# Copies asked for nine tiles ahead, the third weight tile loaded by SyncE, GpSimd's lead grown every two tiles, excitation operands rounded after tiles 8 and 9

## The chip, the cores and the metric

The kernel runs on all 8 cores of one Trainium2 chip, the batch of 2048 rows split into 256 rows a core. The cores do the same work on their own rows and never wait for each other. The time of a run is the device time of the slowest core, in microseconds (us).

## What is computed

```python
x = (emb - bn_mean) * jax.lax.rsqrt(bn_var + BN_EPS) * bn_weight + bn_bias
V0 = x.reshape(x.shape[0], F_FIELDS, E)            # 40 fields of 8
Z = V0.mean(axis=-1)
A = jax.nn.relu(jax.nn.relu(Z @ se_w1.T) @ se_w2.T)
Vse = V0 * A[:, :, None]
# _bilinear_all: t = V @ w_bl per field, then t[:, i] * V[:, j] for the 780 pairs i < j
p = jnp.concatenate([_bilinear_all(Vse, w_bl), _bilinear_all(V0, w_bl)], axis=1)
h = jax.nn.relu(p.reshape(p.shape[0], -1) @ d_w1.T + d_b1)   # 12480 -> 1024
h = jax.nn.relu(h @ d_w2.T + d_b2)                           # 1024 -> 512
return jax.nn.sigmoid(h @ d_w3.T + d_b3)
```

Nearly all the work is the first dense layer, 12480 features by 1024, in float32.

## The kernel before

The 12480 features are cut into 98 tiles (NT = 98) of 128 rows. A "cross" tile multiplies two groups of eight fields with one rotated by c, a "within" tile pairs fields of one group. Tiles 0 to 46 are phase 0 (the fields as normalized), tiles 47 to 97 phase 1 (the fields gated by the excitation). For each tile n these engines work in their own order, and semaphores tie them:

- DVE multiplies two operand tiles into `praw` (`product(n)`, L583 and for special tiles L555, L563, L571). It is one tile ahead of the rest of DVE's work.
- ACT rounds the weights, `round_w(n)`: `whi` from `wraw` (L428), and the feature, `round_feature(n)`: `phi` from `praw` (L441). DVE takes the remainders: `wlo` (L587, `split_w`) and `plo` (L601, `split_feature`).
- PE adds whi·phi (L796), wlo·phi (L799) and whi·plo (L802) into four banks, 12 matmuls a tile, for the two halves of the batch (bt) one after the other. `whi` and `wlo` have four buffers, so `round_w(n)` waits until PE is through with tile n - 4.
- The 512 KB of weights of a tile come into one of six `wraw` buffers. SyncE (SP) loads tile 0 in two halves (L358) and tile 1 (L359), GpSimd (POOL) loads tile 2 and all later ones (L416): tile 2 when tile 0's second half has landed, a later tile n when `wlo` of tile n - ahead is done, with ahead = min(6, 3 + n // 4).

Beside this runs, in the first tiles, the set-up: parts of x arrive on SP's queue in four loads (L352: blocks 0, 1, 2 and then 3 and 4 together, the last called x3 below), DVE centres them (L633), ACT or DVE normalizes them (L460). ACT also writes a table turned by half (`turn_half`, L453, two copies after each of tiles 3 to 6), and, after `round_feature(5)`, the operands of the excitation: the second squeeze weight rounded twice (L499) and the squeezed vector rounded twice (L502). DVE makes their remainders after tile 6 (L611, L613), PE multiplies them (`excite`, L748) after its tile 12, and DVE gates the phase-1 tables after tiles 13 to 15.

SP copies the shifted operands from chip memory to chip memory: `load_twice` (L312, once `whi` of tile 3 is done), `load_left` (L323, 4 copies for each of 13 shifted rotations, the first used by tile 11), `load_within` (L334, up to 8 copies a tile, the first used by tile 16). It asks for them in the order of the tiles. All that holds it back is the ring: four `left` and six `within` buffers. On the same queue and in the same order stand the tables of phase 1, the biases, and eight loads of the second layer's weights (L400), the last of them behind the copies for tile 80; ACT needs all eight after tile 76 (W2_STEP).

Of the kernel before, what the change touches and what calls it, by code (L numbers as in the profile page):

```python
# [76 lines left out]
NT = len(TILES)  # L77
# [16 lines left out]
W_RAW = 6  # L94
# [14 lines left out]

COPIES_AT = 4  # L110

SQUEEZE_AT, EXCITE_AT = 4, 12


def build():
# [26 lines left out]
    def sem(name):  # L142
        return ctx.enter_context(nc.semaphore(name))
# [87 lines left out]
    within_in = [sem(f"within_in{s}") for s in range(WITHIN_RING)]  # L231
    w_in = [sem(f"w_in{s}") for s in range(W_RAW)]
    w_first = [sem(f"w_first{half}") for half in range(HALVES)]
    w_second = sem("w_second")
    w_half = sem("w_half")
    w_lo_half = sem("w_lo_half")
    products, p_hi, p_lo = sem("products"), sem("p_hi"), sem("p_lo")
# [24 lines left out]
    def left_slot(ph, c):  # L262
        return shifted.index((ph, c)) % LEFT_RING
# [5 lines left out]
    def within_slot(n):  # L269
        return withins.index(n) % WITHIN_RING  # L270
# [27 lines left out]
    with ctx, nc.Block() as block:  # L298

        @block.sync  # L300
        def _(sp):
            def load_right():

                for blk in range(NATURAL, len(BLOCKS)):
                    for h, g in enumerate(BLOCKS[blk]):
                        sp.dma_start(v_tab[h * HALF:(h + 1) * HALF, 1, blk, :],
                                     group_rows(v_tab, 1, g, 0, HALF)).then_inc(right_in, 16)

            def load_twice(ph):
                for copy in range(2):  # L310
                    for odd in range(2):
                        sp.dma_start(t_twice[copy * HALF:(copy + 1) * HALF, ph, :, odd, :],  # L312
                                     t_tab[odd * HALF:(odd + 1) * HALF, ph, 0:2, :]).then_inc(twice_in[ph], 16)

            def load_left(ph, c):
                slot, signal = left_slot(ph, c), left_in[left_slot(ph, c)]
                at = shifted.index((ph, c))
                if at >= LEFT_RING:

                    sp.wait_ge(products, crosses[shifted[at - LEFT_RING]][-1] + 1)  # L320
                for h, g, j, n in LEFT_RUNS:
                    src = t_twice[c * EMB:c * EMB + HALF, ph, g // 2, g % 2, :]
                    sp.dma_start(left[h * HALF:(h + 1) * HALF, slot, j:j + n, :],  # L323
                                 src.unsqueeze(1).to_broadcast([HALF, n, NB])).then_inc(signal, 16)

            def load_within(n):
                slot, at, tile = within_slot(n), withins.index(n), TILES[n]
                signal = within_in[slot]
                if at >= WITHIN_RING:

                    sp.wait_ge(products, withins[at - WITHIN_RING] + 1)

                def move(side, p0, rows, ph, g, r0):
                    sp.dma_start(within[p0:p0 + rows, slot, side, :],  # L334
                                 group_rows((t_tab, v_tab)[side], ph, g, r0, rows)).then_inc(signal, 16)

                if tile[0] == "step":
                    straight = HALF - EMB * tile[1]
                    for h, (ph, g) in enumerate(tile[2]):
                        move(0, h * HALF, straight, ph, g, 0)  # L340
                        move(0, h * HALF + straight, HALF - straight, ph, g, 0)
                        move(1, h * HALF, straight, ph, g, HALF - straight)
                        move(1, h * HALF + straight, HALF - straight, ph, g, straight)
                else:
                    quarters = [(tile[1], g) for g in range(4)] if tile[0] == "four" else [(ph, 4) for ph in range(PHASES)]
                    for q, (ph, g) in enumerate(quarters):
                        move(0, q * HALF // 2, HALF // 2, ph, g, 0)
                        move(1, q * HALF // 2, HALF // 2, ph, g, HALF // 2)

            def load_x(part):  # L350
                blks = X_PARTS[part]
                sp.dma_start(v_tab[:, 0, blks, :], x_rows[:, blks, :]).then_inc(x_in[part], 16)  # L352

            load_x(0)
            load_x(1)
            for half in range(HALVES):
                cols = slice(half * BANK, (half + 1) * BANK)
                sp.dma_start(wraw[:, 0, cols], w1[0][:, cols]).then_inc(w_first[half], 16)  # L358
            sp.dma_start(wraw[:, 1, :], w1[1]).then_inc(w_second, 16)  # L359
            load_x(2)  # L360
            load_x(3)

            sp.dma_start(se2[:], se2_cols).then_inc(se_in, 16)
            sp.wait_ge(t_ready, 2)

            sp.wait_ge(w_hi, COPIES_AT)
            load_twice(0)
            sp.wait_ge(twice_in[0], 64)
            load_left(0, 1)

            sp.wait_ge(t_ready, NATURAL)
            sp.wait_ge(v_ready[0], 1)
            sp.wait_ge(v_ready[1], 1)
            sp.wait_ge(v_ready[2], 1)
            for n, tile in enumerate(TILES):
                if tile[0] != "cross":
                    if n in withins:
                        load_within(n)
                elif crosses[tile[1], tile[2]][0] == n:
                    _, ph, c, _, _ = tile  # L380
                    if (ph, c) == (1, 1):
                        sp.wait_ge(twice_in[1], 64)
                    if (ph, c) in shifted and (ph, c) != (0, 1):
                        load_left(ph, c)
                    at = rotations.index((ph, c))
                    if (ph, c) == (0, ROT - 2):

                        sp.wait_ge(gated, 2 * NATURAL)
                        load_right()
                        load_twice(1)  # L390
                    if (ph, c) == (1, 0):

                        sp.dma_start(ident[:], identity).then_inc(ident_in, 16)
                        sp.dma_start(b1s[:], b1.to_broadcast([P, HID1])).then_inc(tail_in, 16)
                        sp.dma_start(b2s[:], b2.to_broadcast([P, HID2])).then_inc(tail_in, 16)
                        sp.dma_start(w3s[:], w3.to_broadcast([P, HID2])).then_inc(tail_in, 16)
                        sp.dma_start(b3s[:], b3.to_broadcast([P, 1])).then_inc(tail_in, 16)
                    if W2_ROTATION <= at < W2_ROTATION + KT2:
                        k = at - W2_ROTATION
                        sp.dma_start(w2raw[:, k, :], w2[:, k, :]).then_inc(w2_in, 16)  # L400
            sp.wait_ge(y_ready, 1)
            sp.dma_start(out.rearrange("b p o -> b (p o)"), y_row[:]).then_inc(out_done, 16)
            sp.wait_ge(out_done, 16)

        @block.gpsimd
        def _(pool):
            nc.gpsimd.memset(ones[:].bitcast(f32), 1.0).then_inc(b2_cleared, 1)
            nc.gpsimd.memset(b2_parts[:].bitcast(f32), 0.0).then_inc(b2_cleared, 1)
            for n in range(2, NT):
                if n == 2:  # L410

                    pool.wait_ge(w_first[1], 16)
                ahead = min(W_RAW, 3 + n // 4)
                if n >= ahead:
                    pool.wait_ge(w_lo, n - ahead + 1)
                pool.dma_start(wraw[:, n % W_RAW, :], w1[n]).then_inc(w_in[n % W_RAW], 16)  # L416

        @block.scalar
        def _(act):
            def round_w(n):  # L420
                if n == 1:
                    act.wait_ge(w_second, 16)
                else:
                    act.wait_ge(w_in[n % W_RAW], 16 * (n // W_RAW + (n % W_RAW > 1)))
                if n >= W_RING:

                    act.wait_ge(tile_done, n - W_RING + 1)
                nc.scalar.activation(whi[:, n % W_RING, :], wraw[:, n % W_RAW, :], ACT.Copy).then_inc(w_hi, 1)  # L428
# [51 lines left out]
            for n in range(2, NT):  # L480
# [10 lines left out]
                    turn_half(1, n - 5)  # L491
                if n == 7:
                    copy_t(2)
                if n == SQUEEZE_AT + 1:

                    act.wait_ge(parts_cleared, 2)
                    act.wait_ge(se_in, 16)
                    for at in (FIRST, SECOND):
                        nc.scalar.activation(se2_parts[at:at + RED, :], se2[:], ACT.Copy).then_inc(squeeze_hi, 1)  # L499
                    act.wait_ge(squeeze_done, 1)  # L500
                    for at in (FIRST, THIRD):
                        nc.scalar.activation(squeezed_parts[at:at + RED, :], squeezed[:], ACT.Copy).then_inc(squeeze_hi, 1)  # L502
# [23 lines left out]
        def _(dve):  # L526
# [157 lines left out]
            for n in range(1, NT):  # L684
# [8 lines left out]
                    centre(3)  # L693
                if n == SQUEEZE_AT:
                    squeeze()
                if n == SQUEEZE_AT + 2:
                    split_squeeze()
                if EXCITE_AT < n <= EXCITE_AT + NATURAL:
                    gate(n - EXCITE_AT - 1)
# [277 lines left out]
```

## Time and profile before

| | us |
|---|---|
| median of 3 runs (lowest, highest) | 298.22 (298.02, 298.31) |
| the profiled execution, its own time | 298.5 |
| span of its slowest core, number 5 | 296.9 |
| spans of its eight cores | 293.9 to 296.9 |
| PE busy | 290.3 |
| DVE busy | 209.1 |
| ACT busy | 153.0 |
| POOL busy | 51.5 |

A span runs from a core's first instruction to its last. In a timeline, a row gives start, duration, engine, line, what is written and read, the number of instructions merged, and in brackets how long the engine stood idle before and what it waited for. PE rows are pipelined, so a row's duration overlaps the next.

### The profile page before, as it was taken

The page shows a single profiled execution, that of the slowest core. Times are in us where ns is not written, and L with a number is a line of the kernel's source. Part 1 is how long each engine was busy: PE and PEld are TensorE (multiplying, and loading weights), DVE is VectorE, ACT ScalarE, POOL GpSimd, SP SyncE. Part 2 cuts the span into 40 slices and gives each one's busy share as a digit, 9 for nine tenths or more (in the row PEclk, how much of TensorE's full clock was granted, in tenths as well). Part 3 has the DMA queues.
Part 4 walks back from the last instruction along what each step waited for, and adds up shares of the span by engine and source line. Part 5 has one row for each costly group of instructions (what it writes and reads, how often), then busy time and mean ns, then how long its engine had stood idle before and what let it go on. Part 6 is the DMA issues. An engine that isn't in the chain of part 4 may idle for free.

```text
span 296.9 us, 5197 instructions; the slowest of 8 cores (293.9 to 296.9 us)
## 1 busy us (share of the span) xinstructions
PE 290.3 (98%) x1295; PEld 235.6 (79%) x1295; DVE 209.1 (70%) x359; ACT 153.0 (52%) x236; POOL 51.5 (17%) x102
## 2 busy tenths in 40 slices
PE   7799999999999999999999999999999999999996
PEld 2478788888888888888888888888888888888885
DVE  4566996996676667667767677667699967775342
ACT  3569664565544554554455544554776565443110
POOL 0212221222211221222122221221122122100000
PEclk9999999999999999999999999999999999999999
DMA  5489899999999989999879996967955655600000
GB/s 156 158 269 248 267 309 298 263 269 321 295 288 326 337 274 290 305 309 292 268 223 264 282 311 181 278 215 219 267 177 205 209 172 195 210 0 0 2 1 0
DMA packets 30122, 66.44 MB, mean 224 GB/s; under 512 B 4743, under 2 KB 15886, under 8 KB 30094
## 3 DMA queue, kind: packets, MB, share of 16 engines
q0 software_dynamic: 13824, 50.34, 54.3%
q1 hardware_dynamic: 16126, 15.68, 20.1%
q8 instruction: 12, 0.20, 0.3%
q14 instruction: 16, 0.13, 0.2%
q10 hardware_dynamic: 144, 0.09, 0.1%
HBM read 55.34 MB, written 0.00 MB: 186 GB/s over the span
## 4 chain that ended last, share of the span: by engine, by line
PE 89%; DMA 5%; ACT 3%; issue 2%; DVE 1%; SPq 0%; ACTq 0%; DVEq 0%; POOLq 0%
PE bank L799 28%; PE bank L802 27%; PE bank L796 27%; DMA wraw<-w 5%; PE bank L830 1%; PE bank L832 1%; PE bank L831 1%; ACT whi L428 1%; ACT h L453 1%; PE bank L821 1%; DVE wlo L587 0%; ACT phi L441 0%; DVE wlo L593 0%; PE bank L791 0%; PE bank L790 0%
## 5 line engine op out<-in xcount | busy, mean ns | idle before, releaser
L587 DVE TENSOR_TENSOR wlo<-wraw,whi 128x1024 fp32r<-128x1024 f32 x97 | 118.8, 1225 | 61.5 <-ACT whi L428 61.3
L428 ACT ACTIVATE whi<-wraw 128x1024 fp32r<-128x1024 f32 x97 | 102.7, 1059 | 98.4 <-PE bank L802 95.1
L799 PE MATMUL bank<-wlo,phi 128*128 128x512 f32 x380 | 117.2, 390 | 0.3 <-DVE wlo L587 0.3
L796 PE MATMUL bank<-whi,phi 128*128 128x512 f32 x380 | 117.4, 390 | 0.0
L802 PE MATMUL bank<-whi,plo 128*128 128x512 f32 x380 | 117.0, 389 | 0.0
L416 POOL DMA_DIRECT2D wraw<-w x96 | 50.8, 530 | 204.7 <-DVE wlo L587 193.8
L799 PEld LDWEIGHTS bank<-wlo,phi 128*128 128x128 f32 x380 | 71.2, 188 | 15.8 <-issue 1.1
L796 PEld LDWEIGHTS bank<-whi,phi 128*128 128x128 f32 x380 | 71.0, 188 | 15.8 <-issue 1.3
L802 PEld LDWEIGHTS bank<-whi,plo 128*128 128x128 f32 x380 | 71.3, 188 | 14.8
L441 ACT ACTIVATE phi<-praw 128x256 fp32r<-128x256 f32 (+1 forms) x98 | 39.5, 403 | 14.3 <-DVE praw L583 10.4
L601 DVE TENSOR_TENSOR plo<-praw,phi 128x256 fp32r<-128x256 f32 x97 | 40.7, 419 | 0.0
L583 DVE TENSOR_TENSOR praw<-left,v_tab 128x256 f32<-128x256 f32 x65 | 27.2, 419 | 0.0
L520 ACT ACTIVATE h1hi<-bank 128x512 fp32r<-128x512 f32 x4 | 2.2, 596 | 12.6 <-PE bank L821 12.6
L848 PE MATMUL bank<-idle 128*128 128x512 bf16 (+1 forms) x15 | 6.0, 591 | 1.9 <-DVE idle L625 1.9
L830 PE MATMUL bank<-w2hi,h1hi 128*128 128x256 f32 (+1 forms) x24 | 7.8, 325 | 0.0
L832 PE MATMUL bank<-w2hi,h1lo 128*128 128x256 f32 (+1 forms) x24 | 7.7, 319 | 0.0
L831 PE MATMUL bank<-w2lo,h1hi 128*128 128x256 f32 (+1 forms) x24 | 7.6, 318 | 0.0
L583 DVE TENSOR_TENSOR praw<-within 128x256 f32<-128x256 f32 (+1 forms) x17 | 7.1, 419 | 0.0
L719 DVE SCALAR_TENSOR_TENSOR h1lo<-bank,h1hi 128x512 fp32r<-128x512 f32 x4 | 2.6, 686 | 5.7 <-ACT h1hi L520 5.7
L848 PEld LDWEIGHTS bank<-idle 128*128 128x128 bf16 x15 | 2.1, 145 | 5.2 <-issue 5.1
L703 DVE TENSOR_TENSOR w2lo<-w2raw,w2hi 128x512 fp32r<-128x512 f32 x8 | 5.5, 684 | 0.0
L716 DVE TENSOR_TENSOR h<-bank,b1s 128x512 f32<-128x512 f32 x4 | 2.6, 686 | 3.4 <-PE bank L792 3.4
(87 smaller groups left out, 85.5 us busy)
## 6 DMA issues: line engine op xcount, KB each, us to landing
wraw<-w POOLq DMA_DIRECT2D x96, 512.0 KB, 6.9
left<-t_twice SPq DMA_DIRECT2D x26, 128.0 KB, 5.9
w2raw<-w SPq DMA_DIRECT2D x8, 256.0 KB, 10.2
left<-t_twice SPq DMA_DIRECT2D x26, 64.0 KB, 5.9
t_twice<-t_tab SPq DMA_DIRECT2D x8, 128.0 KB, 8.8
within<-t_tab SPq DMA_DIRECT2D x10, 56.0 KB
within<-v_tab SPq DMA_DIRECT2D x10, 56.0 KB
wraw<-w SPq DMA_DIRECT2D x2, 256.0 KB, 8.2
```

The costliest lines, as they stand in the source:

```text
L416: pool.dma_start(wraw[:, n % W_RAW, :], w1[n]).then_inc(w_in[n % W_RAW], 16)
L428: nc.scalar.activation(whi[:, n % W_RING, :], wraw[:, n % W_RAW, :], ACT.Copy).then_inc(w_hi, 1)
L441: nc.scalar.activation(phi[0:rows, n % P_RING, :], praw[0:rows, n % P_RING, :], ACT.Copy).then_inc(p_hi, 1)
L583: nc.vector.tensor_tensor(praw[0:rows, n % P_RING, :], a, b, ALU.mult).then_inc(products, 1)
L587: nc.vector.tensor_tensor(wlo[:, n % W_RING, :], wraw[:, n % W_RAW, :], whi[:, n % W_RING, :].bitcast(f32), ALU.subtract).then_inc(w_lo, 1)
L601: nc.vector.tensor_tensor(dst, praw[0:rows, slot, :], phi[0:rows, slot, :].bitcast(f32), ALU.subtract).then_inc(p_lo, 1)
L796: nc.tensor.matmul(h1_bank(bt, h), whole, w[0][h], start=False, stop=False)
L799: nc.tensor.matmul(h1_bank(bt, h), whole, w[1][h], start=False, stop=False)
L802: last = nc.tensor.matmul(h1_bank(bt, h), lo, w[0][h], start=False, stop=False)
L830: nc.tensor.matmul(dst, hi, w2hi[:, k, cols], start=k == 0 and not last_columns(bt, part), stop=False)
L831: nc.tensor.matmul(dst, hi, w2lo[:, k, cols], start=False, stop=False)
L832: last = nc.tensor.matmul(dst, lo, w2hi[:, k, cols], start=False, stop=k == KT2 - 1)
```

## The change

Four edits. SP loads the weights of tile 2 too, behind x's block 2 and ahead of its last part. GpSimd begins at tile 3, with ahead = min(6, 2 + n // 2). SP asks for the copies of tile n only once `product(n - 10)` is done (products >= n - 9). ACT rounds the two excitation operands after tiles 8 and 9, not both after tile 5, and DVE takes the remainders after tile 10, not 6.

```diff
+LEAD = 9
-SQUEEZE_AT, EXCITE_AT = 4, 12
+SQUEEZE_AT, ROUND_AT, EXCITE_AT = 4, 8, 12
...
+            def keep_pace(n):
+                if n > LEAD:
+                    sp.wait_ge(products, n - LEAD)
+
             def load_left(ph, c):
+                keep_pace(crosses[ph, c][0])
...
             def load_within(n):
+                keep_pace(n)
...
             load_x(2)
+            sp.dma_start(wraw[:, 2, :], w1[2]).then_inc(w_third, 16)
             load_x(3)
...
-            for n in range(2, NT):
-                if n == 2:
-
-                    pool.wait_ge(w_first[1], 16)
-                ahead = min(W_RAW, 3 + n // 4)
+            for n in range(3, NT):
+                ahead = min(W_RAW, 2 + n // 2)
                 if n >= ahead:
                     pool.wait_ge(w_lo, n - ahead + 1)
...
-                if n == SQUEEZE_AT + 1:
-
+                if n == ROUND_AT:
                     act.wait_ge(parts_cleared, 2)
                     act.wait_ge(se_in, 16)
                     for at in (FIRST, SECOND):
                         nc.scalar.activation(se2_parts[at:at + RED, :], se2[:], ACT.Copy).then_inc(squeeze_hi, 1)
+                if n == ROUND_AT + 1:
                     act.wait_ge(squeeze_done, 1)
                     for at in (FIRST, THIRD):
                         nc.scalar.activation(squeezed_parts[at:at + RED, :], squeezed[:], ACT.Copy).then_inc(squeeze_hi, 1)
...
-                if n == SQUEEZE_AT + 2:
+                if n == ROUND_AT + 2:
                     split_squeeze()
```

On ACT, from `round_w(5)` to `round_feature(7)` and its copy of a table, the order before is this (`h` is the half-turned table, `se_parts` and `squeezed_parts` the excitation operands):

```order
L428 ACTIVATE whi<-wraw 128x1024
L441 ACTIVATE phi<-praw 128x256
L453 ACTIVATE h<-t_tab 32x256 x2
L499 ACTIVATE se_parts<-se 5x384 x2
L502 ACTIVATE squeezed_parts<-squeezed 5x256 x2
L428 ACTIVATE whi<-wraw 128x1024
L441 ACTIVATE phi<-praw 128x256
L453 ACTIVATE h<-t_tab 32x256 x2
L428 ACTIVATE whi<-wraw 128x1024
L441 ACTIVATE phi<-praw 128x256
L445 ACTIVATE t_tab<-bank 128x256
```

On ACT after the change, the same engine from `round_w(6)` to `round_w(10)`, with its new line numbers:

```order
L436 ACTIVATE whi<-wraw 128x1024
L449 ACTIVATE phi<-praw 128x256
L461 ACTIVATE h<-t_tab 32x256 x2
L436 ACTIVATE whi<-wraw 128x1024
L449 ACTIVATE phi<-praw 128x256
L453 ACTIVATE t_tab<-bank 128x256
L436 ACTIVATE whi<-wraw 128x1024
L449 ACTIVATE phi<-praw 128x256
L506 ACTIVATE se_parts<-se 5x384 x2
L436 ACTIVATE whi<-wraw 128x1024
L449 ACTIVATE phi<-praw 128x256
L510 ACTIVATE squeezed_parts<-squeezed 5x256 x2
```

The four small copies that stood between `round_feature(5)` and `round_w(6)` now stand behind `round_feature(8)` and `round_feature(9)`, two and two.

On SP's queue, at the start of the program after the change (`v_tab` takes x, `wraw` weights, `se` the second squeeze weight):

```order
L362 DMA v_tab<-x_rows 128x256 x2
L368 DMA wraw<-w 128x512 x2
L369 DMA wraw<-w 128x1024
L362 DMA v_tab<-x_rows 128x256
L371 DMA wraw<-w 128x1024
L362 DMA v_tab<-x_rows 128x512
L374 DMA se<-se_cols 5x384
```

The row L371 is new on this queue; the last part of x and the squeeze weight now stand behind it.

## Rows read from the trace of the kernel before

**Rows 1.** The page: its first line, and the engines' busy time.

```profile
span 296.9 us, 5197 instructions; the slowest of 8 cores (293.9 to 296.9 us)
...
PE 290.3 (98%) x1295; PEld 235.6 (79%) x1295; DVE 209.1 (70%) x359; ACT 153.0 (52%) x236; POOL 51.5 (17%) x102
```

**Rows 2.** Spans and granted clock of two of the eight cores.

```profile
core 0: 296.6 us, clock 1.000
...
core 6: 293.9 us, clock 1.000
```

**Rows 3.** Timeline of core 5, 26 to 31 us: ACT, DVE and PE around tile 6.

```profile
26.38 1.07 ACT L499 ACTIVATE se_parts<-se 5x384 fp32r<-5x384 f32 x2
...
28.36 1.06 ACT L428 ACTIVATE whi<-wraw 128x1024 fp32r<-128x1024 f32 x1
...
29.52 1.23 DVE L587 TENSOR_TENSOR wlo<-wraw,whi 128x1024 fp32r<-128x1024 f32 x1 [2.35 <-ACT whi L428]
...
29.87 0.70 PE L796 MATMUL bank<-whi,phi 128*128 128x512 f32 x2
...
30.89 0.70 PE L799 MATMUL bank<-wlo,phi 128*128 128x512 f32 x2 [0.32 <-DVE wlo L587]
```

**Rows 4.** PE's timeline of core 6: first matmuls of tiles 1, 7 and 8.

```profile
12.92 0.73 PE L796 MATMUL bank<-whi,phi 128*128 128x512 f32 x2
...
30.55 0.61 PE L796 MATMUL bank<-whi,phi 128*128 128x512 f32 x2
...
33.27 0.61 PE L796 MATMUL bank<-whi,phi 128*128 128x512 f32 x2
```

**Rows 5.** PE's timeline of core 5: first matmuls of tiles 1 and 8.

```profile
14.77 0.50 PE L796 MATMUL bank<-whi,phi 128*128 128x512 f32 x1
...
36.24 0.61 PE L796 MATMUL bank<-whi,phi 128*128 128x512 f32 x2
```

**Rows 6.** Core 0: PE's first matmul of tile 1; ACT's rounding of tile 4.

```profile
12.59 0.72 PE L796 MATMUL bank<-whi,phi 128*128 128x512 f32 x2
...
21.11 1.06 ACT L428 ACTIVATE whi<-wraw 128x1024 fp32r<-128x1024 f32 x1 [1.96 <-DMA wraw<-w]
```

**Rows 7.** Timeline of core 5: ACT's rounding of tile 9, and DVE's `product(11)`.

```profile
35.27 1.04 ACT L428 ACTIVATE whi<-wraw 128x1024 fp32r<-128x1024 f32 x1
...
41.45 0.42 DVE L583 TENSOR_TENSOR praw<-left,v_tab 128x256 f32<-128x256 f32 x1
```

**Rows 8.** Core 5 by stretches: PE, PEld, DVE, ACT, POOL busy, clock, DMA share, GB/s.

```profile
11.00:12.00 1.00, 0.67 (x3) 0.59 (x4) 1.00 (x3) 0.60 (x2) 0.60 (x1) 1.00 0.06 25
...
13.00:14.00 1.00, 1.00 (x6) 0.75 (x4) 0.97 (x4) 0.69 (x3) 0.93 (x2) 1.00 0.96 324
...
15.00:16.00 1.00, 1.00 (x5) 0.82 (x5) 1.00 (x4) 0.78 (x1) 0.41 (x1) 1.00 0.86 53
```

**Rows 9.** Core 5, SP's loads issued at 2.9 to 4.6 us: size, us to landing.

```profile
wraw<-w SPq DMA_DIRECT2D x1, 512.0 KB, 9.1
...
v_tab<-x_rows SPq DMA_DIRECT2D x1, 256.0 KB, 9.1
```

**Rows 10.** Timeline of core 5: what follows x3's landing, and PE's tile 2.

```profile
15.28 0.41 DVE L633 TENSOR_SCALAR v_tab<-v_tab,head 128x256 f32<-128x256 f32 x1
...
16.68 0.40 ACT L441 ACTIVATE phi<-praw 128x256 fp32r<-128x256 f32 x1
...
18.68 0.74 PE L796 MATMUL bank<-whi,phi 128*128 128x512 f32 x2
```

**Rows 11.** Core 5, SP's copies: first `left`, then landing times of all left and w2raw.

```profile
31.63 2.56 SPq L323 DMA_DIRECT2D left<-t_twice  x4
...
DMA to landing us min/median/max: 2.6/5.9/13.3
...
DMA to landing us min/median/max: 6.5/10.2/16.8
```

**Rows 12.** Timeline of core 5, ACT: the first rounding of the second layer's weights.

```profile
214.10 0.62 ACT L510 ACTIVATE w2hi<-w2raw 128x512 fp32r<-128x512 f32 x1
```

More of the change, by code:

```diff
@@ L233, in build @@
     w_first = [sem(f"w_first{half}") for half in range(HALVES)]
-    w_second = sem("w_second")
+    w_second, w_third = sem("w_second"), sem("w_third")
     w_half = sem("w_half")
@@ L420, in round_w @@
             def round_w(n):
-                if n == 1:
-                    act.wait_ge(w_second, 16)
+                if n in (1, 2):
+                    act.wait_ge((w_second, w_third)[n - 1], 16)
                 else:
-                    act.wait_ge(w_in[n % W_RAW], 16 * (n // W_RAW + (n % W_RAW > 1)))
+                    act.wait_ge(w_in[n % W_RAW], 16 * (n // W_RAW + (n % W_RAW > 2)))
                 if n >= W_RING:
```

## The prediction

> **What bounds the kernel now.** I read the page first: PE is busy 290.3 of the 296.9 us of core 5, the slowest [rows 1]. The chain of waits says the same, PE from about 30 us to 280. So an edit can only pay ahead of tile 10 or so, or cost by making PE wait later. The second view was the spans of the cores: 293.9 us on core 6 and 296.6 on core 0, both at full clock [rows 2]. The time is that of the slowest core, so I asked where the cores differ.
>
> The timeline of PE tells it. On core 6, tile 1 begins at 12.92 and tiles 7 and 8 at 30.55 and 33.27 [rows 4]: a tile is 2.72 us, and PE never waits after tile 1. From there to the end it takes 293.9 - 12.92 = 281.0 us. That is the floor for what follows tile 1, since the matmuls are untouched. On core 5 the same stretch is 296.9 - 14.77 = 282.1, on core 0 it is 296.6 - 12.59 = 284.0 [rows 1, 2, 5, 6]. So, against the floor, core 5 loses 1.1 us and core 0 3.0 us; the rest of their difference is when tile 1 starts. Core 5's loss can be placed: its tile 8 starts 36.24 - 33.27 = 2.97 us behind core 6's, its tile 1 only 1.85 behind [rows 4, 5]. The 1.12 us are lost between these tiles.
>
> The rows there name the work [rows 3]. ACT comes to its excitation copies at 26.38, spends to 28.33 on them, and only then rounds the weights of tile 6 (28.36). DVE had waited 2.35 us for that, makes `wlo` of tile 6 from 29.52 to 30.75, and PE, which had begun the tile at 29.87, waits for it at 30.89. ACT is the busy engine of this stage. Core 6 has the same copies, but its ACT came to them earlier relative to PE and the delay was absorbed.
>
> **The excitation copies, moved.** They take 28.36 - 26.38 = 1.98 us between `round_feature(5)` and `round_w(6)`. Without them `round_w(6)` starts at about 26.38 on core 5 and ends at 27.44; `wlo` follows, 27.5 to 28.7. PE could begin tile 6 five tiles and the set-up matmuls after tile 1: 29.87 less the 0.18 it came late, 29.69, and wants `wlo` about 0.9 later, 30.6. It is there with 1.9 us to spare. ACT's next rounding (tile 7) moves from 30.63 to about 28.7 with it. So the wait is gone, and core 5 gains its 1.1 us.
>
> What the copies delay in their new place: two after `round_feature(8)` (1.07 us) push back `round_w(9)`, two after `round_feature(9)` (0.85) push back `round_w(10)`. PE starts tile 9 some 2.7 us after the 36.24 of tile 8, so at 39.0 [rows 5, 7]. Had nothing else moved, `round_w(9)` would go from 35.27 to about 36.4 and end at 37.4, `wlo` be ready at 38.7, against a need at about 39.9. With the stage before running 1.9 us earlier on ACT and PE only 1.1, more room is left. I cost it at nothing. DVE's two remainders (about 1 us) go from tile 6, where DVE was late, to tile 10; PE's excitation comes after tile 12, at least 4 us later. Without this cover the cost is the 1.1 us of a copy pair.
>
> **Tile 2's weights on SP.** One issue of 0.43 us (as SP's others) goes ahead of the last x part, and its 512 KB ahead of that part's 256. What it gives: core 5's DMA engines moved 25 GB/s, share 0.06, between 11 and 12 us [rows 8], so the transfer fills a hole; and GpSimd's first transfer is then tile 3's, which no longer shares with tile 2's. On core 0 ACT waited 1.96 us for tile 4's weights [rows 6]; such waits are where core 0 loses most of what core 5 does not. I expect part of it to go: between none and the whole of 3.0 - 1.1 = 1.9 us on core 0. It does not touch the slowest core's sum, since core 5 shows no PE loss there.
>
> What it may cost: the last x part. It was issued at 3.9 on core 5 and landed 9.1 us later, at 13.0 [rows 9]. What follows it is a chain: DVE centres it (0.41), ACT normalizes it and rounds feature 2, from 15.28 to 16.68 + 0.40 = 17.08, of which some 0.4 is ACT's wait in between, so 1.4 us of work. PE wants feature 2 at 18.68 [rows 10]. So this part may land as late as 17.28, 4.3 us later than it did. 524 KB take 1.6 us at 324 GB/s and 9.9 at 53, the two ends of the rows [rows 8]. The first is likeliest, since the queue was draining into idle engines; then nothing is lost. The slow rate would cost 9.9 - 4.3 = 5.6 us.
>
> The first weights are ahead of tile 2's on SP's queue, and on core 5 the two loads issued at 2.9 and 3.9 landed at 12.0 and 13.0, in the order asked [rows 9]. The Trainium skill ("DMA: Bandwidth & Descriptors", HWDGE ordering) says that on each DMA engine the descriptors of a queue are consumed in ring order; this trace agrees. By that rule tile 2's weights cannot hold up tile 0's or 1's, but do hold up the last x part, which speaks against this edit.
>
> **GpSimd's lead.** Tiles 3, 4 and 5 are asked for at the same semaphore counts as before; tile 6 to 11 one tile earlier, from 12 on the same. PE never waited for a weight after tile 5 on any core, so this gives nothing by itself. It makes the queue deeper while SP's `t_twice` and first `left` copies run. Those were issued at 31.63 to 34.19 with about 6 us to land, and `product(11)` read them at 41.45 [rows 11, 7]. After the change PE begins tile 11 about 43.4 (1.1 us earlier), so the copies may land at 42.5: some 2 us of slack. GpSimd's weights were under way before the change too while these copies ran, so I take zero; the upper bound, if the landing took the largest of the rows, 13.3 instead of 5.9, is 5 us.
>
> **Nine tiles of pace.** 9 tiles are 24.5 us. Copies for a rotation wait behind up to 8 of a within tile: some 6 us of issuing, then 2.6 for four `left`, and at most 13.3 to land [rows 11]: 21.9. It holds, and before 34 us the wait is met at once. The tightest is the last load of the second layer's weights, behind tile 80's copies: asked for after 8 + 4 copies from products >= 70. That count comes about seven tiles, 19 us, before ACT needs it at 214.10 [rows 12], so near 194; the load goes out near 203.5 and lands 6.5 to 16.8 us later [rows 11], between 210 and 220. At the median (213.7) ACT does not wait; at the worst it waits 6 us, but it rounds each tile's weights four tiles ahead of PE (10.9 us), so PE still need not. Zero.
>
> **Sum.** The profiled execution took 298.5 us, 1.6 over its span. Core 5 goes to 14.77 + 281.0 = 295.8, every other core to at most that by its own tile 1. So 297.4 for an execution like this one. The median of the runs is 0.3 below the profiled one: 297.1. Where in another execution core 5's first weights are not late, the slowest is a core like 0, which gains 1.1 to 3.0. I say 297.0.
>
> **Rivals.**
> (a) The wait is gone but half of it comes back, from ACT still being the busy engine on a core whose weights for tile 4 come late: core 0's `round_w(4)` at 21.11 leads to tile 6's `wlo` just in time or 0.5 late. 297.8, no measurable change or little.
> (b) The start moves: eight cores ask for 512 KB more in the first microseconds and the slowest core's tile 0 weights, already 2 us late on core 5, come 1.1 us later. 298.2, no change. Against it: tile 2's load stood there before, 7 us later, and the order of the queue.
> (c) Slower: the last x part stalls DVE and ACT at tile 2. It decides from a landing 4.3 us late, and makes the kernel slower by over 0.6 from 6.0 us late (87 GB/s for tile 2's weights). At 70 GB/s, nearer the 53 of the rows, it is 7.5 late: 3.2 lost, 1.1 gained, 300.3. For it: that rate came just when weights of the same kind were under way. Against it: it came with GpSimd's transfers in flight, not in the hole before.
> (d) More: core 5's late start is not in the median runs, and the rest gains what core 0 can, 296.0.
>
> **How the numbers follow.** The forecast, with a range of its own from 296.5 to 297.6, has 0.58, (a) 0.13, (b) 0.10, (c) 0.10, (d) 0.09. The range 295.9 to 298.5 leaves out (c) and the tails. Runs of this kernel can tell some 0.2%, 0.6 us, from no change. Faster by more than that (below 297.6): 0.58 + 0.09 and a third of (a), with some of (b) lost to it, 0.72. Within: 0.17. Slower: 0.11.
>
> **What would show it.** In the profile after: `round_w(6)` directly behind the half-turn copies, DVE's wait for it below 1 us, no PE wait in tiles 6 to 8 on any core, and tile 1 to end 281.0 to 281.3 us on each. ACT without waits for tile 2's weights; DVE at L633 (new number 641) without a wait for x. SP with many short waits for `products`. I am wrong if tile 1 begins later than 14.8 on the slowest core, if PE waits between tiles 2 and 5, or if a wait for `left`, `within` or the second layer's weights shows at PE.

## The result, and the profile after

The changed kernel takes 301.57 us (median of 4 runs, 300.53 to 302.12) against 298.12 for the kernel before: ratio 1.011, 95% interval 1.0091 to 1.013. It is slower, on the other side of the forecast and outside its range. The medians, spreads and ratios given for the experiments leave out executions in which the cores of one die ran at a lower granted clock, and those more than 1.5% above the fastest of the same kernel. In the profiled execution (301.43 us) the cores spread from 294.0 to 299.9 us.

The view of the cores shows where to look. Core 0 became faster than it was [rows 2], core 6 slower by 6 us, and four cores have a mean granted clock below full:

```profile
core 0: 294.0 us, clock 1.000
...
core 5: 299.3 us, clock 0.994
core 6: 299.9 us, clock 0.994
core 7: 297.9 us, clock 0.994
```

The part of the change that the prediction was built on worked. On core 6, ACT now goes from `round_feature(5)` over the half-turn copies straight to `round_w(6)`; the excitation copies of [rows 3] are gone from there:

```profile
23.54 0.40 ACT L449 ACTIVATE phi<-praw 128x256 fp32r<-128x256 f32 x1
23.97 0.86 ACT L461 ACTIVATE h<-t_tab 32x256 f32<-32x256 f32 x2
24.85 1.06 ACT L436 ACTIVATE whi<-wraw 128x1024 fp32r<-128x1024 f32 x1
```

And on PE of core 5 the wait of [rows 3] is gone. From the first matmul of tile 1 to that of tile 9 it is 36.32 - 13.23 = 23.09 us; the floor is 33.27 - 12.92 + 2.72 = 23.07 [rows 4]. Its tile 1 starts at 13.23, not at the 14.77 of [rows 5].

```profile
13.23 0.72 PE L804 MATMUL bank<-whi,phi 128*128 128x512 f32 x2
...
36.32 0.61 PE L804 MATMUL bank<-whi,phi 128*128 128x512 f32 x2
```

What it lost, it lost at tile 11. In the waits of core 6 stand three rows that the kernel before does not have in this size:

```profile
DVE praw L591 <- DMA left<-t_twice: 5.2, 1, 5.2
...
PE bank L804 <- ACT phi L449: 2.6, 1, 2.6
...
PE bank L807 <- DVE wlo L595: 1.3, 2, 1.0
```

The timeline of core 6 puts them in order:

```profile
43.41 0.43 DVE L591 TENSOR_TENSOR praw<-left,v_tab 128x256 f32<-128x256 f32 x1 [5.18 <-DMA left<-t_twice]
43.87 0.55 DVE L619 TENSOR_TENSOR se_parts<-se,se_parts 5x384 fp32r<-5x384 f32 x1
43.99 0.42 ACT L449 ACTIVATE phi<-praw 128x256 fp32r<-128x256 f32 x1 [5.83 <-DVE praw L591]
...
44.45 0.41 DVE L621 TENSOR_TENSOR squeezed_parts<-squeezed,squeezed_parts 5x256 fp32r<-5x256 f32 x1
44.55 0.70 PE L804 MATMUL bank<-whi,phi 128*128 128x512 f32 x2 [2.60 <-ACT phi L449]
44.90 1.23 DVE L595 TENSOR_TENSOR wlo<-wraw,whi 128x1024 fp32r<-128x1024 f32 x1
...
46.27 1.19 PE L807 MATMUL bank<-wlo,phi 128*128 128x512 f32 x2 [1.02 <-DVE wlo L595]
```

`product(11)` is the first to read a shifted copy. DVE was ready for it at 38.23 and could start it at 43.41. PE had work until 41.95, so 2.6 of the 5.2 us were hidden and 2.6 were not. Then a second wait follows: DVE does the two excitation remainders (L619, L621) behind the late product and ahead of `wlo` of tile 11, and PE waits 1.02 us more. And PE's clock falls, as the stretches of core 6 show (PEclk is the third number from the end):

```profile
40.00:44.00 4.00, 1.96 (x9) 1.30 (x7) 0.56 (x2) 0.01 (x1) 0.00 (x0) 1.00 0.72 202
...
46.00:49.00 3.00, 2.73 (x7) 2.18 (x8) 3.00 (x7) 1.62 (x3) 1.05 (x2) 0.50 0.43 98
49.00:52.00 3.00, 3.00 (x14) 2.45 (x13) 1.40 (x3) 2.48 (x4) 0.54 (x2) 0.93 0.74 259
```

0.50 is 1.2 GHz where 2.4 is full. What this costs is an estimate from a comparison of cores. Core 5 takes 299.3 - 13.23 = 286.07 us after the start of tile 1, 5.1 over the floor of 281.0; its two waits at tile 11 are 1.91 + 1.02 = 2.9, so 2.1 are left. Core 1, with waits of 0.48 + 1.02 and its clock at full, is 2.1 over the floor, so 0.6 are left beyond its waits. The difference, 1.5 us, is what went with the fallen clock. Cores 2 and 7, whose clock fell too, have 2.2 and 2.1 us beyond their waits, cores 3 and 4, at full clock, 0.5 and 0.6.

Why the copy came late is on SyncE's queue. `left` reads `t_twice`, and SP waits until `t_twice` has landed. Core 6 before, and core 6 after:

```profile
SPq L368 <- DMA t_twice<-t_tab: 7.3, 1, 7.3
```

```profile
SPq L379 <- DMA t_twice<-t_tab: 12.5, 1, 12.5
```

The DMA view over the same wait, from the issue of `t_twice` to its landing, says what moved meanwhile. Core 6 before, 17.0 to 27.1 us (packets, MB, share of 16 engines):

```profile
q0 software_dynamic: 625, 2.29, 76.6%
q1 hardware_dynamic: 576, 0.52, 18.9%
```

Core 6 after, 18.6 to 34.2 us:

```profile
q0 software_dynamic: 1143, 4.16, 88.9%
q1 hardware_dynamic: 576, 0.52, 12.5%
```

The same 0.52 MB of copies (q1) took 15.6 us instead of 10.1, and GpSimd's weights (q0) moved 4.16 MB beside them instead of 2.29. Per microsecond that is 0.27 MB of weights against 0.23, and 0.033 MB of copies against 0.051. `left` was then issued at 34.26, not 27.14; its own landing, 3.2 to 7.0 us, was no slower.

### The profile page after: what moved, and what is told of

Same layout as the page of the kernel before. It is cut to its first block, busy times and chain, and to the rows that moved or that the text cites. A ratio compares the mean times of both kernels' runs of the same rounds, so it can differ in the third digit from the quotient of the medians.

```text
span 299.9 us, 5226 instructions; the slowest of 8 cores (294.0 to 299.9 us)
## 1 busy us (share of the span) xinstructions
PE 290.8 (97%) x1295; PEld 236.2 (79%) x1295; DVE 209.5 (70%) x359; ACT 152.7 (51%) x236; POOL 51.0 (17%) x101
## 4 chain that ended last, share of the span: by engine, by line
PE 84%; DMA 11%; SPq 2%; DVE 1%; issue 1%; ACT 1%; DVEq 0%; ACTq 0%; POOLq 0%
PE bank L807 26%; PE bank L810 26%; PE bank L804 26%; DMA t_twice<-t_tab 4%; DMA wraw<-w 4%; DMA left<-t_twice 2%; PE bank L838 1%; PE bank L840 1%; PE bank L839 1%; SPq L316 1%; SPq L332 1%; PE bank L829 1%; DVE wlo L595 0%; ACT whi L436 0%; PE bank L799 0%
## 5 line engine op out<-in xcount | busy, mean ns | idle before, releaser
L804 PEld LDWEIGHTS bank<-whi,phi 128*128 128x128 f32 x380 | 71.3, 188 | 18.6 <-issue 4.0
L449 ACT ACTIVATE phi<-praw 128x256 fp32r<-128x256 f32 (+1 forms) x98 | 39.5, 403 | 18.6 <-DVE praw L591 16.1
L856 PE MATMUL bank<-idle 128*128 128x512 bf16 (+1 forms) x15 | 4.7, 489 | 1.9 <-DVE idle L633 1.9
```

The source lines that it names most:

```text
L449: nc.scalar.activation(phi[0:rows, n % P_RING, :], praw[0:rows, n % P_RING, :], ACT.Copy).then_inc(p_hi, 1)
L804: nc.tensor.matmul(h1_bank(bt, h), whole, w[0][h], start=False, stop=False)
```

## The experiments

Three suspects stood behind the late copies. Theory A is GpSimd's deeper lead. Theory B is the excitation's move, since it releases weights sooner and brings PE to tile 11 sooner. Theory C is tile 2's weights on SP's queue. The table gives for each kernel the range over its eight cores, in one profiled execution.

| kernel | ratio to before (95%) | SP waits for t_twice | product(11) waits for left | PE's waits at tile 11, summed |
|---|---|---|---|---|
| before | 1 | 5.9 to 9.0 | none | none |
| changed | 1.011 (1.0091 to 1.013) | 10.6 to 13.2 | 3.0 to 5.2 | 0.3 to 3.6 |
| lead_old | 0.999 (0.9958 to 1.0022) | 6.5 to 8.9 | 0 to 2.0 | none |
| lead_only | 1.0037 (1.001 to 1.0064) | 9.5 to 12.8 | 0 to 4.9 | 0 to 2.4 |
| excite_only | 1.0021 (0.9989 to 1.0054) | 6.1 to 9.6 | 0 to 2.9 | 0 to 1.8 |
| pace_excite | 0.9994 (0.9976 to 1.0012) | 5.3 to 8.8 | 0 to 3.1 | 0 to 1.8 |
| third_only | 0.9973 (0.9944 to 1.0002) | 6.0 to 9.0 | 0 to 1.1 | none |
| no_pace | 1.0076 (1.0049 to 1.0104) | 11.8 to 14.5 | 3.3 to 5.1 | 1.3 to 3.1 |
| remainder_early | 1.0033 (1.0001 to 1.0064) | 11.5 to 14.4 | 1.6 to 4.5 | 0 to 2.0 |
| copies_at2 | 0.995 (0.9923 to 0.9978) | 9.6 to 11.0 | 0 to 1.7 | none |
| copies2_only | 1.0007 (0.9995 to 1.002) | 5.8 to 10.5 | none | none |
| excite_remainder | 0.999 (0.9966 to 1.0014) | 7.2 to 8.8 | 0 to 2.5 | 0 to 1.3 |
| best2 | 0.9944 (0.9925 to 0.9963) | 7.0 to 10.3 | none | none |
| copies2_remainder | 0.9938 (0.9921 to 0.9955) | 9.4 to 11.2 | 0 to 2.8 | none |

**Which edit makes the copies late.** lead_old is the changed kernel with one line back:

```diff
-                ahead = min(W_RAW, 2 + n // 2)
+                ahead = min(W_RAW, 3 + n // 4)
```

> The changed kernel with one edit undone: GpSimd's lead is min(6, 3 + n // 4) again (tile 2's weights stay on SyncE). Theory A, the deeper weight queue of GpSimd makes t_twice land late: t_twice's wait on SyncE falls from 12 us to about 7 to 9, product(11) no longer waits for left, the clock does not fall, 296.5 to 297.3. Theory B, it is the excitation's move, which releases weights sooner and brings PE to tile 11 sooner: still a wait of 3 us or more at product(11), 300 to 301.5. Theory C, tile 2's weights on SyncE: the same 300 to 301.5.

Median 297.2 us, in A's window. The wait for `t_twice` fell back to that of the kernel before, and in the profiled execution (295.69 us) PE waits nowhere from tile 1 to tile 11 on any core. Of B and C neither holds as the cause of the late `t_twice`. But `product(11)` still waits for `left` on four cores, where A forecast none, and the executions spread from 295.69 to 299.83 (a further one took 301.22). In these two longest ones a core has a mean clock of 0.994, as the late cores of the changed kernel have: something of the change still costs in some executions.

lead_only is the reverse, the kernel before with the new lead from tile 3 on and nothing else.

> The kernel before with GpSimd's lead min(6, 2 + n // 2) from tile 3 on and nothing else. Theory A: t_twice waits about 12 us, product(11) waits 2 to 4 us for left on the late cores; PE is 1.1 us later at tile 11 than in the changed kernel, so part is hidden: 298.5 to 301. Theories B and C: within 0.2% of before, 298.1.

Median 298.94 us, in A's window, and the interval of its ratio lies above 1. On core 7 SP waits as long as in the changed kernel, and PE waits for the feature of tile 11. There is no second wait on any core, for here the remainders come after tile 6. The two rows are the SP wait and the PE wait of core 7:

```profile
SPq L368 <- DMA t_twice<-t_tab: 12.8, 1, 12.8
```

```profile
43.96 0.70 PE L796 MATMUL bank<-whi,phi 128*128 128x512 f32 x2 [2.42 <-ACT phi L441]
```

So A is shown from both sides: the lead alone lengthens the wait for `t_twice` from 7.7 to 11.6 us in the mean of the eight cores, and taken back alone it gives 7.9.

third_only moves tile 2's weights to SP in the kernel before.

> The kernel before with only tile 2's weights moved to SyncE. Theory A (the lead alone made the copies late): the same as before within 0.2%, t_twice's wait 6 to 9 us. Theory C: t_twice or the start of tile 1 later, 298.7 or more. The last part of x: no DVE wait at L633 over 0.5 us.

Median 297.83 us, `t_twice` at 6.0 to 9.0, no wait of DVE for x over 0.4 us: theory C falls. Whether the move has a small gain of its own (0.27%) the interval leaves just open.

**What the excitation's move costs.** excite_only changes SQUEEZE_AT + 1 and + 2 of the kernel before to the places of the change, pace_excite has the nine-tile pace beside it.

> The kernel before with only the excitation's operands rounded after tiles 8 and 9 and its remainders after tile 10. Theory A: the wait at tile 6 goes, 296.8 to 297.4, no PE wait at tile 11. Theory B: product(11) waits for left, 299 or more.

> The changed kernel with tile 2's weights back on GpSimd and the lead min(6, 3 + n // 4): what stays is the pace of nine tiles and the excitation's move. Theory A: 296.8 to 297.4, as with the excitation's move alone. Theory B: 299 or more. If tile 2 on SyncE helps by itself, this is some tenths slower than the kernel with only the lead undone.

298.39 and 297.55 us, no difference from before that can be told; the 0.3% forecast did not come. The wait at tile 6 is gone in both. But even with the old lead `left` now lands late for `product(11)` on four cores or more. Two things come together. DVE, freed at tile 6, is ready for `product(11)` 1.8 us sooner (at 38.2 in the mean of the cores of excite_only, 40.1 before), and PE too. And the `left` copies, asked for no later than before (28.8 and 29.0), take longer themselves: the slowest of the first four landed after 6.3 to 10.1 us on the eight cores, before after 5.9 to 7.5. Core 7 before, and core 7 of excite_only, their `left` copies issued up to 38.5 us:

```profile
DMA to landing us min/median/max: 3.7/5.5/5.9
```

```profile
DMA to landing us min/median/max: 5.7/7.4/10.1
```

Why these copies take longer with the excitation's move no run shows. Core 1 of excite_only shows what comes of the late copy:

```profile
40.19 0.43 DVE L584 TENSOR_TENSOR praw<-left,v_tab 128x256 f32<-128x256 f32 x1 [2.16 <-DMA left<-t_twice]
...
40.65 0.55 DVE L612 TENSOR_TENSOR se_parts<-se,se_parts 5x384 fp32r<-5x384 f32 x1
...
41.23 0.41 DVE L614 TENSOR_TENSOR squeezed_parts<-squeezed,squeezed_parts 5x256 fp32r<-5x256 f32 x1
...
41.67 1.23 DVE L588 TENSOR_TENSOR wlo<-wraw,whi 128x1024 fp32r<-128x1024 f32 x1
...
43.04 0.70 PE L800 MATMUL bank<-wlo,phi 128*128 128x512 f32 x2 [1.01 <-DVE wlo L588]
```

The copy is 2.2 us late, the feature still arrives in time, but the remainders take 1.0 us in between and that is all of PE's wait. Theory B falls as the cause of the late `t_twice`, but not of a late `left`: the move shortens the slack before `product(11)`, and `left` lands later with it.

remainder_early takes the changed kernel and puts the remainders ahead of `product(11)`:

```diff
-                if n == ROUND_AT + 2:
+                if n == ROUND_AT + 1:
                     split_squeeze()
```

> The changed kernel with DVE's two excitation remainders one tile earlier, ahead of product(11) instead of between it and the weight remainder of tile 11. t_twice and left stay late (t_twice's wait on SyncE 11 to 13 us). If the second PE wait of 1.02 us comes of the remainders behind the late product: it goes to 0.1 or less on each core, and on cores whose sum of waits stays small the clock does not fall; 299.0 to 300.8. If it comes only of the late copies: it stays at 1.0 and the time at 301 to 302.

300.00 us, in its window, with a ratio of 1.0033 where the changed kernel has 1.011. The copies are as late as in the changed kernel, but the second wait is gone on all eight cores. Core 7, DVE and then PE:

```profile
42.15 0.42 DVE L591 TENSOR_TENSOR praw<-left,v_tab 128x256 f32<-128x256 f32 x1 [4.50 <-DMA left<-t_twice]
42.49 1.22 DVE L595 TENSOR_TENSOR wlo<-wraw,whi 128x1024 fp32r<-128x1024 f32 x1
```

```profile
43.29 0.70 PE L804 MATMUL bank<-whi,phi 128*128 128x512 f32 x2 [1.54 <-ACT phi L449]
43.86 0.70 PE L807 MATMUL bank<-wlo,phi 128*128 128x512 f32 x2
```

excite_remainder does the same in the kernel before with the excitation's move.

> The kernel before with the excitation's roundings after tiles 8 and 9 and the remainders ahead of product(11). With the remainders behind it, four of the eight cores waited 0.7 to 1.0 us for the weight remainder of tile 11. If the place of the remainders is the cause, these waits go, and 297.0 to 298.0; if the copies are late even so, PE waits up to 0.7 us for the feature of tile 11 on some cores.

Median 297.45 us, in its window, ratio 0.999; no second wait at tile 11, and a wait of 1.3 us for the feature on one core. The difference to excite_only is on the expected side, but the two intervals overlap.

**Does the pace matter.** no_pace is the changed kernel with LEAD = 99.

> The changed kernel without the pace of nine tiles (LEAD 99, so that no wait for it is met). If the pace does nothing, as predicted: 301.0 to 302.0, with the same waits at product(11). If the pace helps or hurts the weights by its traffic: over 1 us off that, with waits of ACT for weights after tile 12.

300.97 us, at the lower edge of its window, with the same waits at the same place. The pace of nine tiles is not their cause; the two intervals overlap, so a small part of it is not excluded.

**Mending it.** copies_at2 asks for `t_twice` in the changed kernel as soon as tile 1's weights are rounded:

```diff
-COPIES_AT = 4
+COPIES_AT = 2
```

> The changed kernel with t_twice asked for once the weights of tile 1 are rounded (COPIES_AT 2 in place of 4), so some 3 to 4 us earlier. If the copies are late only because GpSimd's deeper queue is ahead of them, most of that is gained at product(11): its wait falls from 3 to 5 us to 0 to 1.5, and 297.5 to 299.5. If the landing stretches by as much as the request is earlier (weights take what they want first): t_twice's wait grows to 15 us, 301 as before.

296.61 us, better than its window and than both kernels. `t_twice` goes out at 12.4 to 14.0 us on the eight cores instead of 15.9 to 18.8, waits 9.6 to 11.0 in spite of the deep lead, and PE waits nowhere at tile 11. SP's wait on core 6:

```profile
SPq L379 <- DMA t_twice<-t_tab: 11.0, 1, 11.0
```

copies2_only gives the kernel before the earlier request alone.

> The kernel before with only the earlier request for t_twice. Before, no core waited for these copies at product(11), and the wait at tile 6 stays: within 0.2% of before, 297.7 to 298.5. If the earlier copies delay the weights of tiles 3 to 5: slower, 298.8 or more, with waits at tiles 3 to 5.

298.21 us: nothing, as expected, since the copies were not late there, and the wait at tile 6 stays (PE waits 0.3 to 1.0 us there on six cores).

copies2_remainder is the changed kernel with both mends, best2 the same with the old lead.

> The changed kernel with both mends: t_twice asked for once tile 1's weights are rounded, and the remainders one tile earlier. If the two causes are what cost it: no PE wait after tile 2 on any core, each core at 281.0 to 281.3 us after the start of its tile 1, 296.0 to 296.9, some 0.5% below the kernel before and at or a little below the one with the earlier request alone. If something else of the change costs time: 297.5 or more.

> As the one before, and GpSimd's lead min(6, 3 + n // 4) again. If a deeper lead has a worth of its own in the first tiles, this is 0.3 or more slower; if not, within 0.2% of it, 296.0 to 296.9. t_twice's wait 1 to 3 us shorter than with the deeper lead.

296.14 and 296.18 us. The first has the lowest ratio of the study, 0.62% below the kernel before, and its six runs lie within 0.8 us. Its interval and that of copies_at2 overlap, so what the second mend adds to the first is not shown. Every core ends 281.0 to 281.3 us after the start of its tile 1, and on the slowest core PE has four waits in all, the first three ahead of tile 1 and the last behind the first layer:

```profile
PE bank L856 <- DVE idle L633: 1.9, 1, 1.9
PE bank L765 <- ACT whi L441: 0.5, 1, 0.5
PE bank L765 <- ACT phi L449: 0.4, 1, 0.4
PE bank L845 <- DVE wraw L741: 0.4, 1, 0.4
```

The deeper lead has no measurable worth: the ratios of copies2_remainder and best2 differ by 0.06%. In best2 core 1 still waited 0.31 us for `wlo` at tile 3 and core 3 at tile 1, so a small one is possible.

## Why the prediction was wrong, step by step

- **What bounds the kernel, and the floor.** Right. PE is the bound, and 281.0 to 281.3 us after tile 1 is what every core shows on which PE does not wait, in the kernel before, in lead_old and in copies2_remainder.
- **The excitation copies, moved: the gain.** Right in place: the wait at tile 6 is gone in every kernel with this edit. Core 5 is at the floor up to tile 9. But the 1.1 us did not become time: excite_only and pace_excite, which have this edit and the old lead, are not measurably faster than the kernel before; in them PE waits at tile 11 on four cores each, for the late product or the remainders behind it.
- **The excitation copies, moved: "I cost it at nothing".** Half wrong. ACT's copies in their new place cost nothing. DVE's remainders do: 1.02 us on seven of eight cores. I checked their distance to PE's excitation, which reads them, and not what stands behind them in DVE's order, `wlo` of tile 11, nor that ahead of them stands the one product that waits for a copy. remainder_early takes the whole of it away.
- **Tile 2's weights on SP.** Right, as far as shown. The last x part did not stall DVE (0.2 us on one core), and the first weights were not later: tile 1 starts at 12.4 to 13.2 in the changed kernel. ACT waits for tile 2's weights on no core, where it waited up to 2.0 us before; for tile 3's it still waits, up to 2.8 us. Core 0 ends 281.6 us after its tile 1, not 284.0.
- **"GpSimd's lead ... I take zero".** This step failed, and with it the sign. I had named the mechanism and a bound of 5 us, and dismissed it because weights were already under way in the kernel before. The runs show the size: SP waits 3.9 us longer for `t_twice` from the lead alone, on core 6 of the changed kernel 5.2. The slack I worked out for core 5, 2 us, was near: there `t_twice` took 15.6 us from its issue to that of `left` instead of 11.4, and of these 4.2 us PE waited 1.9. I also weighed the landing of `left` only. The chain has two landings, and the first was the one that stretched.
- **Nine tiles of pace.** Right, as far as no_pace can tell, and the second layer's weights were in time (ACT has no wait for them). SP's waits for `products` are not many short ones, but 13 on core 6, the longest 7.9 us.
- **The sum.** It had no term for the clock. On the four cores with the most idle time it added about 1.5 us to 2.1 to 3.6 us of waiting. The 14.77 that it starts from changes with the execution: on every core of the changed kernel tile 1 starts by 13.23, on one core of excite_only at 15.14.
- **The rivals.** Slower had 0.11, by way of the last x part. The mechanism that decided was written down in a step and given neither a rival nor a chance, though its own bound, a landing 7.4 us longer against some 2 of slack, was a cost of 5 us.

By terms, core 6 after tile 1: 299.9 - 12.72 = 287.2, 6.2 over the floor. Of these 3.6 are the two waits at tile 11; about 0.6 came before tile 9 (one wait of 0.32 at tile 1 among them). The remaining 2.0 go with the fallen clock and the restart of PE.

What stays open is how the weights take the copies' time. All queues together moved 281 GB/s before and 302 after on core 6. The Trainium skill ("DMA: Bandwidth & Descriptors", Arbitration) says that a DMA engine takes turns between the queues that have work, a packet at a time. By that the depth of the other queue would matter only as far as it has work more of the time; the weights' share of the engines did rise, from 76.6% to 88.9%, but no run here separates this from another cause.

## What to carry to other kernels

Look for the first consumer of each transfer chain, add up all landings of the chain, and compare with how much of PE's work is left at that point; here a deeper prefetch on one queue was paid by the transfers of the other. When a wait on the critical engine is removed upstream, the slack of everything later shrinks by as much, so ask what is late next before taking the gain. When small work is moved in an in-order engine, look at what stands right ahead of it (can that wait?) and right behind it, not only at who reads its result.

## What the runs showed of the hardware that was not expected

Moving a request some 4 us earlier moved its landing by some 6, in the mean of the eight cores and with the same lead: `t_twice` asked for at 12.4 to 14.0 us had landed at 25.6 to 27.8 (copies_at2), asked for at 15.9 to 18.8 at 31.0 to 34.3 (the changed kernel). The `left` copies could become slower while `t_twice` did not, as in excite_only. And the granted clock fell to 0.50 for some 3 us after PE had been idle for 2.60 and 1.02 us (core 6), and also after one wait of 2.03 us (core 5 of remainder_early, mean 0.993), but not after waits of 0.73 and 1.01 us (core 4 of the changed kernel), nor on core 5 of no_pace, whose PE waited 2.04 and 1.02 us there. Two cores of no_pace with nearly the same waits, 0.96 and 1.02 us on core 0, 0.97 and 1.02 us on core 2, went different ways: the first has a mean clock of 0.994, the second 1.000.
